# Edge groups by fixed blocks of 128 target nodes, 49 in place of 52, with 25 counting steps a block in place of 26

**Trace summary.** The page is one execution under the profiler, slowest core; times in us unless marked ns, Lnnn a source line. Parts: engine busy times, 40 slices in busy tenths (PEclk is TensorE's granted clock), DMA queues, the critical chain, the costliest instruction groups (busy, mean ns, idle before and its releaser), DMA issues.

```text
span 1385.6 us, 34694 instructions
## 1 busy us (share of the span) xinstructions
PE 1296.9 (94%) x9990; PEld 1169.6 (84%) x9990; DVE 1127.3 (81%) x4265; ACT 676.6 (49%) x1531; POOL 450.6 (33%) x649
## 2 busy tenths in 40 slices
PE   1999999999899999999999999999999999985994
PEld 0788888888679999999999999999999999974773
DVE  5999999998997788888888888888777888864773
ACT  1566666666124444444444444444444444433772
POOL 3233443333671022222222222222222222223775
PEclk9999999999899999999999999999999999996998
DMA  9411111111689200000000000000000000043651
GB/s 221 71 41 40 44 41 40 44 44 46 168 205 278 62 9 8 8 8 8 8 8 8 8 8 8 11 12 8 8 8 8 8 8 8 8 130 101 200 173 39
DMA packets 66973, 74.66 MB, mean 54 GB/s; under 512 B 22626, under 2 KB 50128, under 8 KB 66741
## 3 DMA queue, kind: packets, MB, share of 16 engines
q1 hardware_dynamic: 41702, 45.87, 12.7%
q0 software_dynamic: 17728, 26.61, 7.0%
q10 hardware_dynamic: 7504, 1.74, 0.6%
HBM read 37.78 MB, written 40.44 MB: 56 GB/s over the span
## 4 chain that ended last, share of the span: by engine, by line
PE 70%; DVE 17%; issue 8%; DVEq 1%; DMA 1%; POOL 1%; ACT 0%; POOLq 0%; ACTq 0%
PE ps L898 23%; PE ps L899 22%; PE ps L888 10%; DVE ohr L1132 4%; PE ps L1028 3%; DVE vals L1110 3%; PE ps L809 3%; PE ps L1037 3%; PE ps L792 2%; PE ps L1018 2%; DVE x_sb L1279 1%; DVE den L1212 1%; DMA dst_i<-in_dst 1%; DVE yt L1168 1%; PE ps L908 1%
## 5 line engine op out<-in xcount | busy, mean ns | idle before, releaser
L898 PE MATMUL ps<-yy,cnt_T 128*126 128x258 f32 x2600 | 700.9, 303 | 7.3 <-DVE x_sb L1279 5.8
L899 PE MATMUL ps<-yy,cnt_T 128*126 128x256 f32 x2600 | 647.6, 281 | 0.0
L718 ACT CAST cnt_T<-ps 128x512 fp32r<-128x512 f32 x650 | 379.8, 588 | 429.7 <-PE ps L888 426.8
L898 PEld LDWEIGHTS ps<-yy,cnt_T 128*126 128x126 f32 x2600 | 488.0, 188 | 17.2 <-DVE x_sb L1279 9.6
L899 PEld LDWEIGHTS ps<-yy,cnt_T 128*126 128x126 f32 x2600 | 487.7, 188 | 0.0
L1250 DVE TENSOR_SCALAR ohs<-iota_b,cols 128x256 bf16<-128x256 bf16 x1300 | 379.9, 293 | 0.0
L1249 DVE TENSOR_SCALAR oht<-iota_b,cols 128x128 bf16<-128x128 bf16 x1300 | 333.6, 257 | 9.7 <-PE ps L888 3.7
L888 PE MATMUL ps<-ohs,oht 128*128 128x256 bf16 x1300 | 250.2, 277 | 0.0
L568 POOL TENSOR_SCALAR fve<-x_sb 125x1 f32<-125x1 f32 x50 | 13.6, 273 | 349.3 <-DVE x_sb L1294 313.9
L1274 DVE TENSOR_SCALAR cm<-ps 125x2 f32<-125x2 f32 x25 | 4.0, 160 | 127.3 <-PE ps L899 127.3
L888 PEld LDWEIGHTS ps<-ohs,oht 128*128 128x128 bf16 x1300 | 79.5, 98 | 28.7
(11 more groups left out here) (195 smaller groups left out, 2068.3 us busy)
## 6 DMA issues: line engine op xcount, KB each, us to landing
y_table<-yt SPq DMA_DIRECT2D x50, 250.0 KB
tokens_in<-nobody SPq DMA_DIRECT2D x2, 5200.0 KB, 29.6
xs<-tokens_in SPq DMA_DIRECT2D x40, 260.0 KB, 2.9
x_sb<-in_x SPq DMA_DIRECT2D x1, 4928.0 KB
w_sb<-in_w SPq DMA_DIRECT2D x1, 2088.1 KB
w_sb<-in_w SPq DMA_DIRECT2D x1, 2048.0 KB
out<-ys,xs POOLq DMA_INDIRECT x80, 2.5
yy<-y_table,window_ix POOLq DMA_INDIRECT x52, 3.7
```

The source lines that it names most:

```text
L718: act.copy(cnt_T[par][:].rearrange("p t h n -> p (t h n)"), ps[:, par, :]).then_inc(a_cn, 1)
L898: pe.matmul(ps[0:NB + 1, 2 + h, 0:D + 2], w, yy[:, g, D:YW], start=(first and t == 0), stop=False)
L899: mm = pe.matmul(ps[0:NB + 1, 2 + h, 0:D], w, yy[:, g, 0:D], start=False, stop=(last and t == 1))
```

**Timings so far.**

- time, median of 3 runs: 1389.17 us (1387.8 to 1389.46)
- time of the profiled execution: 1388.3 us, span 1385.6 us
- busy, share of the span: TensorE 94%, its weight loads 84%, VectorE 81%, ScalarE 49%, GpSimd 33%
- chain of waits that ended last, by engine: TensorE 70%, VectorE 17%, issue 8%
- first stage, 21 to about 350 us: VectorE 99.6% busy in its middle
- attention, to 413 us; counting blocks, to about 1230 us: blocks 32.9 us apart

**Reference program.**

```python
xn = layernorm(x)
agg = segment_sum(xn[src], dst, 6250); cnt = segment_sum(1, dst, 6250)
mean = agg / max(cnt, 1)
x = x + (xn @ W1.T + b1 + mean @ W2.T + b2) + attention(xn)   # linear attention, 8 heads
x = x + experts(layernorm(x))   # 32 experts, one for each node
```

**Change tried.** Group w now holds the edges whose sorted index lies in [128 w, 128 w + 128), for 49 fixed groups. Where such a group begins in the edge list depends on the data, so the kernel loads the sorted list once, samples every tenth entry, counts for each group how many samples lie below it (two VectorE operations and one matmul) and writes 49 beginnings. SyncE reads each beginning into a register and issues two transfers with it (source and target indices, 128 partitions x 18 edges), 98 in all, where four transfers on two queues had been. The groups overlap, so each edge gets a mark of whether it belongs to its group. The edges are prepared in two parts, the first 10 groups after step 2 of the first stage and the other 39 after step 4, and the routing of group 0 begins at step 4, not 0. The remaining 44 tiles of x are loaded by SyncE behind the 98 transfers. A group has 18 edges a partition, so the routing operations have 18 columns for each partition where they had 16. The windows are plain runs of table rows, fetched 7 windows in one transfer. A block has 25 steps, the last with one group and with a count buffer and a PSUM bank of its own.

```diff
-GC = 16
-NG = 52
+GC = 18
+NG = 49
...
+FC = 16
+FG = 52
+FE = 128 * FC
+EF = FG * FC
+ROW = 10
+ER = E // 128
+NR = ER // ROW
+NR2 = NR + 1
+BEGIN = 10
+LATE = 4
...
-QP = NG // 2
+QP = (NG + 1) // 2
 RING = 8
...
-LAST = (NG - 1) * GC
-TWICE = NG * GE - E
...
-FREE = 25
+FIRST = 14080
+FREE = FIRST // YW
...
-WL = 5
-BEHIND = 2736
+WL = 7
+BEHIND = 4288
...
+def place_of(q):
+
+    return 2 if q == QP - 1 else q % 2
+
+
+def of_step(q):
+
+    return range(min(2, NG - 2 * q))
...
+        BANK = (0, 1, 7)
...
-        def load_windows(eng, t, w):
-
-            eng.dma_start(t[:, 0:LAST].rearrange("p (g c) -> p g c", c=GC),
-                          w[0:(NG - 1) * GE].rearrange("(g p c) -> p g c", p=128, c=GC)).then_inc(r_ld, 16)
-            eng.dma_start(t[:, LAST:EC], w[E - GE:E].rearrange("(p c) -> p c", c=GC)).then_inc(r_ld, 16)
+                eng.dma_start(t[:, 0:(FG - 1) * FC].rearrange("p (g c) -> p g c", c=FC),
+                              w[0:(FG - 1) * FE].rearrange("(g p c) -> p g c", p=128, c=FC)).then_inc(done, 16)
+                eng.dma_start(t[0:rows, (FG - 1) * FC:EF],
+                              w[(FG - 1) * FE:(FG - 1) * FE + rows * FC].rearrange("(p c) -> p c", c=FC)).then_inc(done, 16)
+                eng.dma_start(t[rows:rows + 1, (FG - 1) * FC:(FG - 1) * FC + last - rows * FC],
+                              w[(FG - 1) * FE + rows * FC:E].rearrange("(p c) -> p c", p=1)).then_inc(done, 16)
 
         @block.sync
         def _(sp):
-            load_windows(sp, src_i, src)
+            sp.dma_start(dst_rows[:], dst[0:128 * ER].rearrange("(p c) -> p c", c=ER)).then_inc(r_ld, 16)
             for a, b in HALVES:
                 sp.dma_start(x_sb[a:b, 0:EARLY, 0:D], x_v[a:b, 0:EARLY]).then_inc(s_in0, 16)
             sp.dma_start(bias_sb[:], bias3.rearrange("a d -> () a d").to_broadcast([128, 3, D])).then_inc(s_w, 16)
             sp.dma_start(wp_sb[:], wproj.rearrange("(c p) o -> p c o", p=128)).then_inc(s_w, 16)
+            sp.wait_ge(r_start, 1)
+            for w in range(NG):
+                begin = sp.value_load(starts[0:1, w:w + 1], min_val=0, max_val=E - GE)
+                for t, a in ((src_i, src), (dst_i, dst)):
+                    sp.dma_start(t[:, w * GC:(w + 1) * GC], a[bass.ds(begin, GE)].rearrange("(p c) -> p c", c=GC)).then_inc(r_win[int(w >= BEGIN)], 16)
             for a, b in HALVES:
                 sp.dma_start(x_sb[a:b, EARLY:NS, 0:D], x_v[a:b, EARLY:NS]).then_inc(s_in, 16)
             sp.dma_start(rw_sb[:], rw.rearrange("(c p) o -> p c o", p=128)).then_inc(s_rt, 16)
...
@@ -475,8 +502,8 @@
                     gp.wait_ge(a_wh, k + 1)
                     gp.tensor_tensor(l, w, h.bitcast(F32), ALU.subtract).then_inc(p_wl, 1)
 
-            run_mixed(gp, [(AHEAD, NS, of_pair(root1)), (AHEAD + 4, NS, add_root), (AHEAD + 4, NS, add_exponents)], AHEAD + 7,
-                      {1: low_weights})
+            low_weights()
+            run_mixed(gp, [(AHEAD, NS, of_pair(root1)), (AHEAD + 4, NS, add_root), (AHEAD + 4, NS, add_exponents)], AHEAD + 7)
...
-            def window(g):
-
-                gp.sem_inc(alone_gp, 1)
-                gp.indirect_dma_start(yy[:, g, 0:2 * D], None, y_table,
-                                      bass.IndirectOffsetOnAxis(ap=window_ix[:, g:g + 1], axis=0)).then_inc(w_in[g // WL], 16)
+            def windows(k):
+
+                a, b = k * WL, min(k * WL + WL, NG)
+                whole = min(b, N // 128)
+                gp.dma_start(yy[:, a:whole, 0:2 * D], y_table[a * 128:whole * 128].rearrange("(w p) d -> p w d", p=128)).then_inc(w_in[k], 16)
+                if b > whole:
+                    gp.dma_start(yy[0:N - whole * 128, whole, 0:2 * D], y_table[whole * 128:N]).then_inc(w_in[k], 16)
 
...
-                for g in range(NG):
-                    if g >= FREE:
-                        gp.wait_ge(v_qs, min(-(-((g + 1) * YW - NG * D) // (2 * D)), G))
-                    window(g)
+                for k in range(-(-NG // WL)):
+                    b = min(k * WL + WL, NG)
+                    wait(gp, v_qs, min(-(-(b * YW - FIRST) // (2 * D)), G))
+                    if b == NG:
+                        gp.memset(yy[:, NG - 1, :].bitcast(F32), 0.0).then_inc(p_one, 1)
+                        gp.wait_ge(p_one, 2)
+                    windows(k)
                 gp.memset(yy[:, FREE:NG, 2 * D:YW].bitcast(F32), 1.0).then_inc(p_one, 1)
...
+                if isinstance(s, int) and s == 3:
+                    act.wait_ge(r_prep, 2)
...
-            load_windows(act, dst_i, dst)
...
-            run_mixed(act, [(AHEAD + 1, NS, of_pair(norm)), (2, NG, store_slots), (AHEAD + 3, NS, kv_act), (AHEAD + 2, NS, xt_high),
+            run_mixed(act, [(AHEAD + 1, NS, of_pair(norm)), (LATE + 2, NG, store_slots), (AHEAD + 3, NS, kv_act), (AHEAD + 2, NS, xt_high),
...
-                act.copy(cnt_T[par][:].rearrange("p t h n -> p (t h n)"), ps[:, par, :]).then_inc(a_cn, 1)
+                act.copy(cnt_T[par][:].rearrange("p t h n -> p (t h n)"), ps[:, BANK[par], 0:(256 if par == 2 else 512)]).then_inc(a_cn, 1)
...
-                pe.matmul(ps[0:1, 1, 0:1], good[:, 3:4], ones_f[:, 0:1], start=True, stop=True).then_inc(pe_fit, 1)
+                pe.matmul(ps[0:1, 1, 0:2], ones_f[:, 0:1], good[:, 0:2], start=True, stop=True).then_inc(pe_fit, 1)
 
             pe.wait_ge(q_c, 15)
-            pe.wait_ge(r_v, 1)
-            pe.matmul(ps[:, 4, 0:NG], ones_f[0:1, :], first_d[0:1, 0:NG],
-                      start=True, stop=True).then_inc(pe_base, 1)
+            pe.wait_ge(r_rows, 1)
+            pe.matmul(ps[0:1, 4, 0:NG], ones_f[:, 0:1], row_n[:], start=True, stop=True).then_inc(pe_rows, 1)
...
-            run_mixed(pe, [(2, NG, route), (AHEAD + 5, NS, context), (AHEAD + 3, NS, kvyz), (AHEAD + 2, NS, tr), (0, NG, ranks)],
-                      AHEAD + 7, {NG + 2: fit})
+            run_mixed(pe, [(LATE + 2, NG, route), (AHEAD + 5, NS, context), (AHEAD + 3, NS, kvyz), (AHEAD + 2, NS, tr), (LATE, NG, ranks)],
+                      AHEAD + 7, {LATE + NG + 2: fit})
...
 
-            def count(n, buf, par):
+            def count(n, q):
 
                 pe.wait_ge(v_o, n + 1)
                 wait(pe, a_cn, n - 1)
-                for t in range(2):
-                    mm = pe.matmul(ps[:, par, t * 256:(t + 1) * 256], oht[:, buf, t, :], ohs[:, buf, t, :], start=True, stop=True)
+                buf = ring(q)
+                for t in of_step(q):
+                    mm = pe.matmul(ps[:, BANK[place_of(q)], t * 256:(t + 1) * 256], oht[:, buf, t, :], ohs[:, buf, t, :], start=True, stop=True)
                 mm.then_inc(pe_a, 1)
 
-            def add_up(n, q, par, first, last):
+            def add_up(n, q, first, last):
 
                 pe.wait_ge(a_cn, n + 1)
-                for t in range(2):
+                for t in of_step(q):
                     g = q * 2 + t
                     for h in range(2):
-                        w = cnt_T[par][:, t, h, 0:NB + 1]
+                        w = cnt_T[place_of(q)][:, t, h, 0:NB + 1]
                         pe.matmul(ps[0:NB + 1, 2 + h, 0:D + 2], w, yy[:, g, D:YW], start=(first and t == 0), stop=False)
-                        mm = pe.matmul(ps[0:NB + 1, 2 + h, 0:D], w, yy[:, g, 0:D], start=False, stop=(last and t == 1))
+                        mm = pe.matmul(ps[0:NB + 1, 2 + h, 0:D], w, yy[:, g, 0:D], start=False, stop=(last and g == NG - 1))
                 mm.then_inc(pe_d, 1)
 
...
-            v.wait_ge(r_ld, 64)
-            then(v.tensor_copy(first_d[0:1, 0:NG], dst_i[0:1, :].rearrange("p (g c) -> p g c", c=GC)[:, :, 0:1].rearrange("p g a -> p (g a)")))
-
-            then(v.tensor_scalar(nb_i[:], src_i[:], (NS + 1) / 2, 1.0 / NS, ALU.add, ALU.mult))
-            then(v.scalar_tensor_tensor(tile_f[:], nb_i[:], -float(NS), src_i[:], ALU.mult, ALU.add))
-            then(v.tensor_scalar(blk_i[:], tile_f[:], 0.5, -0.25, ALU.mult, ALU.add))
-            then(v.tensor_copy(blk[:], blk_i[:]))
-            then(v.scalar_tensor_tensor(half_f[:], blk_i[:], -2.0, tile_f[:], ALU.mult, ALU.add))
-            then(v.scalar_tensor_tensor(vs[:], half_f[:], 128.0, nb_i[:], ALU.mult, ALU.add))
+            v.wait_ge(r_ld, 16)
+            v.wait_ge(r_pad, 2)
             v.wait_ge(q_c, 15)
-            then(v.tensor_tensor(blk[:, LAST:EC], blk[:, LAST:EC], twice[:], ALU.add))
-
-            v.wait_ge(pe_base, 1)
-            then(v.tensor_scalar(base_f[:], ps[:, 4, 0:NG], -1.0, None, ALU.add))
-            then(v.tensor_tensor(vd[:].rearrange("p (g c) -> p g c", c=GC), dst_i[:].rearrange("p (g c) -> p g c", c=GC),
-                                 base_f[:].rearrange("p (g a) -> p g a", a=1).to_broadcast([128, NG, GC]), ALU.subtract))
-
-            def windows():
-
-                then(v.tensor_reduce(top[:, 0:1], vd[:], mybir.AxisListType.X, ALU.max))
-                then(v.tensor_reduce(top[:, 1:2], vd[:], mybir.AxisListType.X, ALU.min))
```

(133 more changed lines are left out.)

6 lines of the change are left out of this document (3 added, 3 removed).

**Predicted.** The prediction took TensorE to bound the counting stage and VectorE the first stage. Routing about 60 us later against 45 us back gave 1402 us, range 1368 to 1432; chances 0.38 faster, 0.06 within 0.2%, 0.56 slower.

**Outcome.** The edit cost 3.5% of the run time.

| | before | after |
|---|---|---|
| time, median of 4 runs | 1388.49 us (1387.66 to 1389.46) | 1437.2 us (1434.71 to 1439.78) |
| ratio after to before | | 1.0351, 95% interval 1.0326 to 1.0375 |
| span of the profiled execution | 1385.6 us | 1437.4 us |

The kernel became 3.5% slower, 48.7 us by the medians and 51.8 us by the two spans (the profiled execution after, 1439.17 us, is one of the two longer of its four). The counting blocks gave about what was hoped; the first stage lost twice that.

The account below looks back on a forecast made before the run.

Parts of the forecast that it names:

- a late start of routing against cheaper blocks: First stage against counting stage: routing starts about 60 us later, counting blocks give 45 us back; chance of slower 0.56.
- Three groups fewer in 25 blocks give 45 us: Counting stage, bound by TensorE: a group is worth about 0.6 us, so 75 x 0.6 = 45 us come back.
- A step with 18 columns costs 0.5 us more, and 49 such steps come out even with 52: First stage, VectorE: 0.5 us more on a 6.0 us step; 49 steps against 52, about 320 us either way.
- The counting of the beginnings takes until about 18 us: Before the window loop: row starts must land and be counted, estimated at about 18 us.
- A window costs 1.23 us of SyncE, the read taken as one more issue of 0.43 us: SyncE's loop: 49 x 1.23 = 60 us, last window near 80 us, its preparation ending near 88.
- VectorE waits about 3 us for the rest of x: First stage: x is queued behind the windows, its own issue took 23.5 us; VectorE may wait some 3 us more.
- That is about 60 us later, near 1402 us: Whole kernel: routing, begun at 21.1 us before, starts about 60 us later, against 45 us back, giving near 1402 us.
- It ends faster if the reads hide behind the issues: SyncE's loop: it would take 49 x 0.8 = 39 us, the time near 1381 us; chance of faster 0.38.

**Why the prediction was wrong.**

The main cause: preparing the last 39 groups, and with it nearly all routing, waited for a loop on SyncE in which 49 times a register is read and two small transfers are issued. The loop ran from 18.5 to 94.75 us; VectorE, which sets the pace of the first stage, stood still for 15.8 us until the first 10 groups were there, for 53.7 us until the other 39 were, and for 10.3 us more for x, which was queued behind the loop. Attention began 89.0 us later than in the kernel before (437.3 against 348.3 us), and the counting blocks gave back 42.8.

The prediction named this mechanism, a late start of routing against cheaper blocks, and mis-sized the delay: 60 us forecast, 89.0 measured. The step that failed most is the price of a window on SyncE, put at 1.23 us with the unmeasured register read taken as one more issue; it was 1.56 us on average, 16 us over the loop. Beside it the stated delay is 10 us less than its own terms add up to, and the wait for x was 10.3 us and not 3.

Three runs and the changed kernel show the cause as a slope of one. With the edges in six large transfers from fixed places, which leaves some edges out, the second preparation began at 29.0 us and the time was 0.9845 of the kernel before; with 98 transfers at constant addresses 65.5 us and 1.0122; with the change as it is 96.0 us and 1.0351; with a read for each transfer 124.9 us and 1.0554. Between neighbours the start moved by 36.5, 30.5 and 28.9 us, and the time by 39, 32 and 28 us.

Point by point, the steps of the prediction:

- *Three groups fewer in 25 blocks give 45 us.* Right: blocks came 31.07 us apart instead of 32.90, and 25 x 1.83 = 46 us; from the first block to the last one's counts it was 42.8.
- *A step with 18 columns costs 0.5 us more, and 49 such steps come out even with 52.* Near enough: steps went from 6.03 to 6.32 us in the middle of the stage, 0.29 us more. 48 steps between the first and the last group at 6.32 are 303 us; the kernel before took 304.4 us for 51 (30.1 to 334.5). The changed kernel took 318.7 us (107.4 to 426.1), about 15 us above that 303, and 14.3 us of these are named waits: 10.3 for x, 2.2 for ScalarE, 1.8 for TensorE.
- *The counting of the beginnings takes until about 18 us.* Right: the first transfer was issued at 18.5 us.
- *A window costs 1.23 us of SyncE, the read taken as one more issue of 0.43 us.* Mis-sized: 1.56 us, so the loop took 76 us and not 60, and the second preparation ended at 102.9 us and not 88. With the beginnings as constants, without the reads, a window took 0.95 us; with a second read for each window the preparation came 28.9 us later: a read is about 0.6 us (0.62 and 0.59), and the two issues alone are 0.95 us and not 0.8. No row read ahead showed a read; the bound from the nearest row was too low. The Trainium skill, DMA: Bandwidth & Descriptors, "Latency and other measured facts", states a floor of about 600 ns for a tensor_load; these two runs agree for the read as a whole, of which the load instruction itself is 0.27 us.
- *VectorE waits about 3 us for the rest of x.* Mis-sized: 10.3 us. Its issue began only at 94.75 us and took 16.6 us; VectorE was at step 7 at 117 us, and the data was there at 127. With x issued ahead of the windows on ScalarE's queue the kernel stood at 1.0247 of the kernel before, 14.5 us less than the change as it is.
- *That is about 60 us later, near 1402 us.* Here the sum itself failed: from 21.1 to 88 us are 67, and the 3 us for x make 70; no term accounts for the 10 us less. (With 60 and 45 the sum on 1389 us is 1404, not 1402.) With the loop's 16 us and 7 more for x the terms give 93; the trace shows 89.0. The terms as written would have given 1414 us; the undersized loop and x are most of the rest, and smaller misses partly cancel: 2 us less from the blocks, 4.5 us more behind them, 4 us less of delay than the corrected terms give.
- *It ends faster if the reads hide behind the issues.* They didn't hide, and an issue at a constant address took longer than one behind a read (0.43 against 0.33 to 0.38 us), so that the loop without any read was still 46 us, not 39. Even without reads the kernel was slower than before (1.0122 of its time).

The direction, a late start outweighing cheaper blocks, was forecast and is what happened; its size was not. A lower TensorE clock was no main cause. It was granted at half (0.50, 1.2 GHz) between 96 and 103 us, where the engine stood, and from 200 us on it was 1.00 with VectorE setting the pace. From the start of the second preparation to attention it took 341.3 us, and 340.4 us with six transfers, where no 54 us of standstill came before: that standstill left no more than about 1 us behind it.

**What to carry to other kernels.**

Addresses that depend on data turn a bulk load into a serial loop on the issuing engine: count rounds x (reads + issues), here 49 rounds in 76 us, and ask which in-order engine waits for the last round, and what else is queued behind on the same engine. When the gain and the delay are of one size, bound a price that no row shows (here the register read) from both sides, and add up the terms as written; here the 98 issues without any read were enough to make the change a loss (1.0122). Splitting the preparation into a small first and a large second part, 10 groups and 39, hid little: VectorE worked for 7 us on the first part and the steps behind it, reached the second part at 42 us, and its data was 54 us away.

**What the runs showed of the hardware.**

- A register read from SBUF cost SyncE about 0.6 us (0.59 by adding 49 reads, 0.62 by taking 49 out), 0.27 of it the load and 0.15 the register operations that follow. At constant addresses transfers of 9 KB went out one each 0.47 us (46 us for 98), while the DMA engines were at 0.22 of their time; a single issue took 0.43 us there and 0.33 to 0.38 us behind a read.
- The 4.5 us that were lost after the blocks are in the experts' stage, which begins with a TensorE clock of 0.50 in both kernels. Two stretches of 20 us from there (the clock stands before DMA share and GB/s), before:

```profile
1250.00:1270.00 20.00, 5.04 (x21) 3.87 (x21) 5.39 (x21) 4.31 (x13) 5.44 (x9) 0.50 0.44 136
1270.00:1290.00 20.00, 19.99 (x123) 15.55 (x122) 13.45 (x37) 13.14 (x37) 11.46 (x12) 0.92 0.38 118
```

and after:

```profile
1300.00:1320.00 20.00, 7.48 (x30) 5.96 (x31) 4.73 (x17) 5.05 (x15) 2.93 (x4) 0.50 0.40 124
1320.00:1340.00 20.00, 19.99 (x101) 15.02 (x99) 11.71 (x30) 11.05 (x31) 10.42 (x11) 0.77 0.33 105
```

The same multiplications ran longer at 1.2 GHz before the clock rose to 2.4 (a mean of 0.77 against 0.92 in the second stretch), although nothing in that stage was changed. From the first to the last store of the results it was 105.7 us after and 101.7 before. In the four runs that start from the changed kernel it was 105.7 (constant beginnings), 105.3 (six transfers), 105.8 (x ahead) and 101.8 us (a read for each transfer). The last has the change in full, so the change does not force these 4 us; but four of the five profiles with it show them, one execution each, and the cause stays open.
